# A decoder layer on one core: low-rank weight preparation inside the retention rows, one address map

**Trace summary.** The page is one execution under the profiler, slowest core; times in us unless marked ns, Lnnn a source line. Parts: engine busy times, 40 slices in busy tenths (PEclk is TensorE's granted clock), DMA queues, the critical chain, the costliest instruction groups (busy, mean ns, idle before and its releaser), DMA issues.

```text
span 1482.6 us, 17921 instructions
## 1 busy us (share of the span) xinstructions
PE 1410.9 (95%) x7360; PEld 1169.4 (79%) x7360; DVE 688.8 (46%) x1446; ACT 348.4 (23%) x590; POOL 236.1 (16%) x196
## 2 busy tenths in 40 slices
PE   6999999999999999565999999999999999999997
PEld 5888888888888887443888888888888888888885
DVE  4374747474747473968334324243253342432413
ACT  4212121212121212223322222222222222222321
POOL 4130303030303031426300101001010010010200
PEclk9999999999999999665999999999999999999998
DMA  6000202020202021747000202002010020020000
GB/s 240 20 9 1 86 0 86 1 86 1 86 1 86 1 80 45 211 105 198 34 0 1 68 1 68 0 1 68 1 40 29 1 68 1 1 68 1 29 1 29
DMA packets 40690, 68.71 MB, mean 46 GB/s; under 512 B 9184, under 2 KB 9312, under 8 KB 40448
## 3 DMA queue, kind: packets, MB, share of 16 engines
q1 hardware_dynamic: 40608, 67.56, 14.4%
HBM read 51.82 MB, written 15.73 MB: 46 GB/s over the span
## 4 chain that ended last, share of the span: by engine, by line
PE 47%; issue 5%; DVE 2%; DMA 1%; POOL 0%; SPq 0%; ACT 0%; POOLq 0%; DVEq 0%
PE pup L985 7%; PE pup L983 7%; PE pup L984 7%; PE pdn L983 7%; PE pdn L985 7%; PE pdn L984 7%; PE pxa L1004 2%; PE pxa L1033 1%; PE pxa L996 1%; DVE w_new L232 1%; PE pxa L1023 0%; PE pxa L1024 0%; DMA mask_s<-in_mask 0%; POOL x2b L1318 0%; DVE x_tok L1244 0%
## 5 line engine op out<-in xcount | busy, mean ns | idle before, releaser
L1157 DVE TENSOR_TENSOR hid_l<-hid,hid_h 128x512 fp32r<-128x512 f32 x128 | 94.3, 737 | 437.3 <-ACT hid_h L1116 437.3
L1115 ACT ACTIVATE hid<-pup,bup_s 128x512 f32<-128x512 f32 x128 | 88.2, 689 | 514.1 <-PE pup L985 514.1
L983 PE MATMUL pdn<-wd_h,hid_h 128*128 128x512 f32 x512 | 204.1, 399 | 0.0
L985 PE MATMUL pup<-x_l,w_h 128*128 128x512 f32 x512 | 200.2, 391 | 0.0
L983 PE MATMUL pup<-x_h,w_h 128*128 128x512 f32 x512 | 200.2, 391 | 0.0
L984 PE MATMUL pup<-x_h,w_l 128*128 128x512 f32 x512 | 199.9, 390 | 0.0
L985 PE MATMUL pdn<-wd_l,hid_h 128*128 128x512 f32 x512 | 199.9, 390 | 0.0
L984 PE MATMUL pdn<-wd_h,hid_l 128*128 128x512 f32 x512 | 199.4, 389 | 0.0
L386 PE MATMUL acc<-w_h,x_h 128*128 128x512 f32 x256 | 105.1, 411 | 13.1 <-POOL x_l L827 10.0
L985 PEld LDWEIGHTS pdn<-wd_l,hid_h 128*128 128x128 f32 x512 | 96.1, 188 | 20.9
L983 PEld LDWEIGHTS pup<-x_h,w_h 128*128 128x128 f32 x512 | 96.7, 189 | 20.1
(11 more groups left out here) (154 smaller groups left out, 2316.3 us busy)
## 6 DMA issues: line engine op xcount, KB each, us to landing
x_tok<-in_x SPq DMA_DIRECT2D x8, 1024.0 KB, 5.6
out<-z_out SPq DMA_DIRECT2D x30, 256.0 KB, 2.1
x_raw<-in_xT SPq DMA_DIRECT2D x7, 1024.0 KB, 8.0
x_scratch<-x_tok SPq DMA_DIRECT2D x7, 1024.0 KB, 4.3
x_tok<-x_scratch SPq DMA_DIRECT2D x7, 1024.0 KB, 5.5
x_raw<-in_qup SPq DMA_DIRECT2D x16, 256.0 KB, 4.3
qk_tok<-in_sup SPq DMA_DIRECT2D x32, 128.0 KB, 4.5
x2b<-in_qdn SPq DMA_DIRECT2D x16, 256.0 KB, 4.9
```

Source lines behind the costliest of these rows:

```text
L983: nc.tensor.matmul(dst, lh, rh, start=first, stop=False)
L985: return nc.tensor.matmul(dst, lh, rl, start=False, stop=last)
L1115: nc.scalar.activation(hid[:, f % 2, :], pup[f % 2][:, :], ACT.Relu, bias=bup_s[:, f:f + 1])
L1157: return nc.vector.tensor_tensor(dst, a, hi.bitcast(F32), ALU.subtract)
```

**Timings so far.**

| | before |
|---|---|
| median of three runs (lowest) | 1483.41 us (1481.01 us) |
| the profiled execution's own time | 1484.35 us |
| its span | 1482.6 us |
| mean granted TensorE clock | 0.966 |
| TensorE (PE) matmuls busy | 1410.9 us, 95% |
| VectorE (DVE) busy | 688.8 us, 46% |
| ScalarE (ACT) busy | 348.4 us, 23% |
| GpSimd (POOL) busy | 236.1 us, 16% |

**Computes.**

```python
def dequant4bit(q, scale):
    return (q.astype(jnp.float32) - 7.5) * jnp.repeat(scale, 64, axis=1)
# retention: q, k rotated; decay[i, j] = gamma**(i - j) for j <= i
scores = jnp.einsum('bhid,bhjd->bhij', q, k) * decay
ret = jnp.einsum('bhij,bhjd->bhid', scores, v)   # then normalised per row and head, gn_weight, gn_bias
attn = mish(x @ wg.T) * y @ wo.T
x = layernorm(x + attn)
x = layernorm(x + masked_softmax(x @ ctx.T / sqrt(512)) @ ctx)
up = dequant4bit(w_up_q, w_up_scale).T           # 512 x 2048; down: 2048 x 512
hid = relu(x @ up + b_up + x @ w_up_lora_a @ w_up_lora_b)
x = layernorm(x + hid @ down + b_down + hid @ w_down_lora_a @ w_down_lora_b)
```

**Patch.** The two phases become one program with one map of buffers at fixed addresses. The map begins at byte 18432 of each partition, a multiple of 2 KB, and the constants lie below it. The 32 pieces of the feed-forward weights form eight groups of four. Group b+1 is loaded, dequantised and given its low-rank product (the new step "L") beside row b+1's projections, and is stored to device memory in full precision; x_raw, the buffer of the next row's input, holds the pieces meanwhile. The stored weights are loaded again at the end of the retention rows, and their high and low parts are made there and beside the first feed-forward row. The cross attention of row 0 moves in between the pairs of the last retention row. The core of the diff:

```diff
-PASS_BOTH = [("ST", 0), ("ST", 1), ("ST", 2), ("G", 0), ("V", 0), ("ST", 3), ...
+PASS_BOTH = [("L", 0), ("ST", 0), ("L", 1), ("ST", 1), ("L", 2), ("ST", 2), ("G", 0), ("V", 0), ("L", 3), ("ST", 3),
...
+        first, base = 16512, 18432
+        def at(kb, name, shape, dt=F32):
+            return nc.alloc_sbuf_tensor_at(name, shape, dt, offset=base + int(kb * 1024))
...
+        # SyncE
+            def group(g):
+                sp.dma_start(x_raw[0:LK, 2, :], la[g]).then_inc(lora_in, 16)
+                sp.dma_start(x_raw[0:LK, 3, :], lb[g]).then_inc(lora_in, 16)
+                load_piece(g, 0)
+                sp.wait_ge(st_hi, 2 * (g + 1))
+                sp.wait_ge(st_lo, 2 * (g + 1))
+                load_piece(g, 1)
+                for n in range(2):
+                    store_piece(g, n)
+                    stored(g, n)
+                    load_piece(g, n + 2)
...
+            def store_x1(b):
+                sp.wait_ge(x1_done, b + 1)
+                sp.dma_start(x1s[b]..., x_tok[:, :, :]).then_inc(x1_out, 16)
+                sp.wait_ge(x1_out, 16 * (b + 1))
...
+            for b in range(-1, B - 1):
...
+                    sp.wait_ge(xs_hi, NK * (b + 1))
+                    sp.wait_ge(xs_lo, NK * (b + 1))
+                group(b + 1)
+                if b + 2 < B:
+                    sp.dma_start(x_raw[:, :, :], xT[b + 2]...).then_inc(x_in, 16)
...
+                if b >= 0:
+                    store_x1(b)
+                    sp.dma_start(x_tok[:, :, :], x[b + 1]...).then_inc(xtok_in, 16)
...
+        # TensorE
+            def lora(g, n, bank):
+                if n == 0:
+                    pe.wait_ge(st_hi, 2 * (g + 1))
+                    pe.wait_ge(st_lo, 2 * (g + 1))
+                nc.tensor.matmul(bank[:, :], st_a[0:LK, n * P:(n + 1) * P], st_b[0:LK, :], ...).then_inc(lora_done, 1)
...
+                for p in range(NP):
+                    if b >= 0 and p:
+                        scores(b, p)
+                    project_qk(b + 1, p)
...
+                        if p:
+                            stage(b, "L", p - 1)
+                            stage(b, "ST", p - 1)
+                        retention(b, p)
...
+            b = B - 1
+            retention(b, 0)
+            transpose_x1(0, 0)
+            transpose_x1(0, 1)
+            scores(b, 1)
...
+            for c in range(NC):
+                project_out(b, c)
+            for k in range(NK):
+                transpose_x2(0, k)
+            up(0, 0)
...
+        # VectorE
+            def scale_weights(g, n):
+                dve.wait_ge(q_in[n % 2], 48 * (2 * g + n // 2 + 1))
+                nc.vector.scalar_tensor_tensor(q_slot(n), q_slot(n).bitcast(I32), -7.5, s_slot(n), ALU.add, ALU.mult)...
+            def add_lora(g, n):
+                dve.wait_ge(deq_done, 4 * g + n + 1)
+                dve.wait_ge(lora_done, 4 * g + n + 1)
+                nc.vector.tensor_tensor(q_slot(n), q_slot(n), bank[:, :], ALU.add).then_inc(w_done, 1)
...
+                    if b >= 0 and p:
+                        mask_scores(b, 2 * p)
+                        mask_scores(b, 2 * p + 1)
+                        scale_weights(g, p - 1)
+                        pair_variance(b, p - 1)
+                    rotate(b + 1, p)
...
+                        if p:
+                            pair_affine(b, p - 1)
+                            add_lora(g, p - 1)
+                        pair_moments(b, p)
...
+        # GpSimd: lora_lo makes the low parts of the two low-rank factors (16 partitions x 512 each)
+                if b >= 0:
+                    lora_lo(b + 1)
+                for p in range(NP):
+                    if b >= 0 and p:
+                        rstd(b, p - 1)
+                    rotate(b + 1, p)
```

More of the change, by code:

```diff
@@ L159 @@
[L159 to L248, removed]
@@ new lines, in decoder_kernel @@
+        rot_a, rot_b = at(194, "rot_a", [P, 2, NH, ROT]), at(196, "rot_b", [P, 2, NH, ROT])
+        hid_l = at(194, "hid_l", [P, 2, S], F32R)
+        st_a, st_b = at(198, "st_a", [P, 512], F32R), at(200, "st_b", [P, 512], F32R)
+        p_T, ctx_T, sm = at(198, "p_T", [P, NC * P], F32R), at(200, "ctx_T", [P, NK, M]), at(201, "sm", [P, NC, M])
+        tab_s = at(202, "tab_s", [P, NC, 4 * ROT + 2 * NH])
+        cst = nc.alloc_sbuf_tensor_at("cst", [P, 3 * P], F32, offset=first)
+        small = [204.25]
@@ L390, in project_qk @@
             def project_qk(b, c):
-                first = isinstance(b, int) and b == 0 and c == 0
-                if c == 0:
-                    if not (isinstance(b, int) and b == 0):
-                        pe.wait_ge(s_read, (NC - 1) * b)
-                else:
+                if c:
                     pe.wait_ge(qk_read, NC * b + c)
+                elif b:
+                    pe.wait_ge(s_read, (NC - 1) * b)
                 ts = slice(c * P, (c + 1) * P)
@@ L399, in project_qk @@
                 for n, k in order if c else sorted(order, key=lambda x: x[1]):
-                    if first and n == 0:
+                    if c == 0 and n == 0 and b == 0:
                         pe.wait_ge(first_hi, k + 1)
@@ L410, in project_qk, with pass_bank @@
                 last.then_inc(qk_done, 1)
[L412 to L416 removed]
+            def pass_bank(b, what, n):
+                i = PASSES.index((b, what, n))
+                if i >= 2:
+                    before, kind, m = PASSES[i - 2]
+                    if kind == "L":
+                        pe.wait_ge(w_done, 4 * (before + 1) + m + 1)
+                    else:
+                        pe.wait_ge(pas_read, pass_reads(i - 2))
+                return pas[i % 2]
             def project_v(b, c, bank):
[L419 removed]
+                if b == 0 and c == 0:
                     pe.wait_ge(w_hi, 3)
@@ L428, in project_gate @@
             def project_gate(b, p, bank):
[L429 removed]
+                if b == 0 and p == 0:
                     pe.wait_ge(w_hi, 1)
@@ new lines, in transpose_x1 @@
+            def transpose_x1(b, k):
+                if k == 0:
+                    pe.wait_ge(x1_in, 16 * (b + 1))
+                if k == 0 and b == 0:
+                    pe.wait_ge(qk_read, NC * B)
+                    pe.wait_ge(s_read, (NC - 1) * B)
+                if k >= 2:
+                    pe.wait_ge(t1_read, NK * b + k - 1)
+                for c in range(NC):
+                    last = nc.tensor.transpose(pxa[k % 2][:, c * P:(c + 1) * P], x1[:, c, k * P:(k + 1) * P], ident)
+                last.then_inc(t1_done, 1)
@@ new lines, in memory_scores, with transpose_probs @@
+            def memory_scores(b):
+                pe.wait_ge(t1_read, NK * (b + 1))
+                pe.wait_ge(ctx_inn, 64 * (b + 1))
+                for c in range(NC):
+                    for k in range(NK):
+                        last = nc.tensor.matmul(pxa[0][:, c * M:(c + 1) * M], x1_T[:, k, c * P:(c + 1) * P],
+                                                ctx_T[:, k, :], start=(k == 0), stop=(k == NK - 1))
+                last.then_inc(xsc_done, 1)
+            def transpose_probs(b):
+                pe.wait_ge(split_hi, b + 1)
+                pe.wait_ge(split_lo, b + 1)
+                for c in range(NC):
+                    last = nc.tensor.transpose(pxa[1][:, c * P:(c + 1) * P],
+                                               sm2[:, c, :, :].rearrange("p a m -> p (a m)"), ident)
+                last.then_inc(ta_done, 1)
@@ new lines, in read_memory @@
+            def read_memory(b, c):
+                if c == 0:
+                    pe.wait_ge(ta_read, b + 1)
+                    pe.wait_ge(ctxl_done, b + 1)
+                if c >= 2:
+                    pe.wait_ge(rd_read, NC * b + c - 1)
+                ts = slice(c * P, (c + 1) * P)
+                nc.tensor.matmul(pxa[c % 2][:, :], p_T[:, ts], ctx_h[:, :], start=True, stop=False)
+                nc.tensor.matmul(pxa[c % 2][:, :], p_T[:, ts], ctx_l[:, :], start=False, stop=True).then_inc(rd_done, 1)
@@ new lines, in transpose_x2, with up @@
+            def transpose_x2(b, k):
+                if k == 0:
+                    pe.wait_ge(x2_done, b + 1)
+                if k >= 2:
+                    pe.wait_ge(t2_hi, NK * b + k - 1)
+                    pe.wait_ge(t2_lo, NK * b + k - 1)
+                for c in range(NC):
+                    last = nc.tensor.transpose(pxa[k % 2][:, c * P:(c + 1) * P], x1[:, c, k * P:(k + 1) * P], ident)
+                last.then_inc(t2_done, 1)
+            def up(b, f):
+                if b == 0 and f == 0:
+                    pe.wait_ge(pas_read, pass_reads(len(PASSES)))
+                if b == 0 and f % 4 == 0:
+                    pe.wait_ge(up_hi, f // 4 + 1)
+                    pe.wait_ge(up_lo, f + 4)
+                if b or f >= 2:
+                    pe.wait_ge(hid_done, NF * b + f - 1)
+                fs = slice(f * P, (f + 1) * P)
+                for k in range(NK):
+                    if f == 0:
```

(343 more changed lines are left out.)

1046 lines of the change are left out of this document (362 added, 684 removed).

**After the run.** New time over old: 1.0415, so slower.

The kernel became slower: 1545.14 us (median of four runs, 1542.08 to 1545.72) against 1483.47 us, a ratio of 1.0415 with a 95% interval of 1.040 to 1.043. Of the four runs of the kernel before, one took 4945 us; the median of the other three is the 1483.41 us shown above. The profiled execution's span is 1543.9 us against 1482.6, the mean granted clock 0.964 against 0.966.

The account below looks back on a forecast made before the run. TensorE was taken to bound the retention and feed-forward rows, idling only around the last retention row. 1483 - 42 + 17 + 51 + 4 = 1513, set to 1510 us as stalls hide some VectorE cost; likeliest 1480 to 1538.

Parts of the forecast that it names:

- The late loads: Retention rows 2 to 7: factors land behind store and x_tok load, TensorE waits; 8.5 us with fallen clock, six times, 51 us.
- the price of the dequantisation beside the rows: Beside the retention rows: two more 0.7 us VectorE operations in three pair steps, four low-rank products; 17 us in seven rows.
- The clock: Retention rows 2 to 7: a fallen clock raises the late-load delay from about 6.7 to 8.5 us a row.
- The first row: First retention row, whose next input comes late: adds 4 us.
- The saving after the rows: Last retention row to first up matmul: 32 dequantisations leave the path; 106 us becomes an estimated 64, saving 42 us.
- The way to the other side: Retention rows: small loads land before TensorE needs them, the stalls vanish and the kernel takes about 1460 us.

**Why the prediction missed.**

The main cause of the 62 us lost is two kinds of waits of TensorE in the retention rows, and both are questions of order: 41.9 us in six rows for the low-rank factors, whose loads stand behind a store and a load of 1 MB each, and 32.1 us in seven rows for a bank of PSUM (the memory that TensorE writes its results to) which the low-rank product holds. With the two orders changed, and the whole of the work kept, the kernel took 1447.8 us instead of 1545.1; the 97.3 us are more than the 74.0 us of waits because the clock falls behind them. Putting the head statistics ahead of the low-rank product, so that the two banks change places, took 48.9 us off the kernel, and issuing the small loads ahead of the large transfers then took another 48.4 us; in the other order the loads took 39.1 and the banks 58.2 us. What is left of the change is a gain of 35 us over the kernel before.

The direction was forecast (1510 us, slower), the size was not: 1545 us lies above the range of 1480 to 1538. Up to the store of the seventh row, 124.1 us were lost against 72 forecast; behind it 62.8 us were won against 42.

- *The late loads* were forecast as a wait before the first low-rank product in six rows, 51 us with the fallen clock. That held: the wait measured 6.85 us in a row and 41.9 in six (about 5.5 a row were read from the rows of before), and moving the loads was worth 39.1 us alone and 48.4 us once the other wait was gone. One part of it did not show: the next projection, which was to be delayed by a further 1.2 us (to 6.7 in all) behind GpSimd's rotation, did not wait for it in the row from 252 to 345 us.
- *The step that failed* is the price of the dequantisation beside the rows: "cost about 2.5 us a row: 17 us in seven rows". It added up the lengths of VectorE's two operations and of the four products, against VectorE's free time, and put the bank that the product occupies at nothing. As a price of the work itself it was near: with both kinds of waits removed, a row takes 77.4 us against 74.15, of which 1.6 us are matmul time (0.9 for the four products, an estimate from steps of 0.23 us) and 1.7 us other short waits. But the low-rank product also holds one of the two banks that the gate and value products need, until VectorE has reached the addition. TensorE waited 32.1 us for that in seven rows, and 48.9 us hung on it in all (58.2 with the loads already moved). That it was the place of the addition more than its length is shown: with both operations cut to one of 512 columns the wait was still 24.3 us and the kernel 1536.1 us, and with the banks exchanged and the operations whole it was gone.
- *The clock* was priced at under 2 us a row, behind the late loads alone. In the row from 252 to 345 us the matmuls took 81.3 us, against 75.7 in a row without the two kinds of waits: 5.5 us. With the late loads as the only ones left they took 78.4 us, 2.7 more. So in that row 93.15 - 74.15 = 19.0 us are 6.85 for the late factors, 5.0 for banks (2.99 and 1.59 for the addition, 0.46 for a copy by ScalarE), 5.5 of slower matmuls, and 1.6 of other and further matmul time.
- *The first row*, whose next input comes late, was to add 4 us. The first store went out 11.5 us later than before; with the banks exchanged alone it was 2.1 us, with the loads moved too 4.5, so most of the 11.5 too was the bank.
- *The saving after the rows* was taken as 42 us and is 62.8 us from the seventh store to the end. One reason is a misread row: the retention matmul at 599.6 us, taken for the last row's first, belongs to its second pair, whose group begins at 598.81. The first was at 589.55, so the stretch up to the first up matmul was 116.2 us and not 106; after it is 769.4 - 711.8 = 57.6 us, against 64 forecast. This error made the forecast too slow and hid part of the other one.
- *The way to the other side* was that the small loads land in time and the kernel takes about 1460 us. That condition is not enough: with those loads in time and nothing else changed the kernel took 1506 us.
- *The address of the map* was not priced, and between the two places tried it makes no difference that can be measured: 1544.1 us with the map 384 bytes lower, where it begins at no multiple of 2 KB, against 1545.1.

The timeline of the kernel before shows the misread row:

```profile
589.55 0.94 PE L493 MATMUL pret<-q_T,state 128*128 128x128 f32 x6 [1.37 <-DVE sc_T L684]
...
598.81 1.43 PE L493 MATMUL pret<-q_T,state 128*128 128x128 f32 x5 [0.19 <-DVE sc_T L684]
```

**What to carry to other kernels.**

Work that is moved beside a full engine has three prices: its length, the buffers and banks that it holds until its last reader's turn comes, and the place of its loads in the one queue that issues everything. The first came to about 3 us a row here, near the forecast of 2.5; the other two, which add no work at all, came to 97 us in the whole kernel, with the clock that fell behind them. Before moving work, write down for each bank who frees it and where that instruction stands in its engine's program, and put small loads that the next step needs ahead of large transfers that it does not.

**What the runs showed of the hardware.**

Short waits cost more than their length, because TensorE's clock falls behind them. In the row from 252 to 345 us of the kernel after, the granted clock is 0.50 from 267.2 to 272.4 us behind the wait of 6.85 us, 0.52 from 293.0 to 296.5 behind the one of 2.99, and 0.50 from 303.9 to 306.6 behind the one of 1.59, which follows a stretch of small products with another wait of 0.46. This is the lower of the two levels, 1.2 instead of 2.4 GHz. The same six small matmuls take 1.63 us there and 0.91 one pair later, and the steps from one 512-column matmul to the next are 0.43 us instead of 0.23:

```profile
268.07 1.63 PE L490 MATMUL pret<-q_T,state 128*128 128x128 f32 x6
...
279.05 0.91 PE L490 MATMUL pret<-q_T,state 128*128 128x128 f32 x6
...
293.96 0.63 PE L373 MATMUL pas<-x_l,w_h 128*128 128x512 f32 x1
294.39 0.63 PE L371 MATMUL pas<-x_h,w_h 128*128 128x512 f32 x1
...
296.73 0.39 PE L371 MATMUL pas<-x_h,w_h 128*128 128x512 f32 x1
296.95 0.39 PE L372 MATMUL pas<-x_h,w_l 128*128 128x512 f32 x1
...
303.88 0.79 PE L371 MATMUL pas<-x_h,w_h 128*128 128x512 f32 x1 [1.59 <-DVE x_raw L994]
304.48 0.63 PE L372 MATMUL pas<-x_h,w_l 128*128 128x512 f32 x1
304.90 0.63 PE L373 MATMUL pas<-x_l,w_h 128*128 128x512 f32 x1
```

In a row with both kinds of waits removed the longest wait is 1.1 us, and the granted clock stays at 1.00.

The Trainium skill, "TensorE: Matmul & The Clock Gate", section "Wait — 56ns, not 53.3ns?", gives 426.7 ns between the starts of two 512-column matmuls at the lower clock and 215.7 ns at the higher. The first agrees with the 0.43 us here, the second is below the 0.23 us that these split products took. With only one of the two kinds of waits left in a row, the matmuls still took 79.1 us (bank waits left) and 78.4 us (late loads left), against 75.7 with neither and 81.3 with both: the short bank waits, 4.6 us in the row, went with about as much slow matmul time as the single wait for the late loads. Taking both away gave 9.3 us more than the two edits had given alone, little more than the 7 us of doubt on that difference; why it is more is not shown.
